# Sandwich layer on eight cores: three FFN column blocks tile by tile instead of two, with one f row buffer and another place for the second x1 buffer

### What is the reference?

```python
x = x + layernorm(s4(layernorm(x)))          # long convolution along the 4096 columns of a row
x = x + layernorm(ffn(layernorm(x)))         # x is (1, 8192, 4096)

def ffn(x):                                  # kernel (weight) is 4096 x 4096, float32
    base_out = x @ kernel + bias
    b = gate.shape[0]
    x_flat = x.reshape(b, -1, 4096)
    A_eff = einsum('bn,nri->bri', gate, lora_A)
    B_eff = einsum('bn,nor->bor', gate, lora_B)
    Ax = einsum('bri,bti->btr', A_eff, x_flat)
    delta = einsum('bor,btr->bto', B_eff, Ax) + (x_flat @ lora_A_shared.T) @ lora_B_shared.T
    return base_out + delta.reshape(base_out.shape)
```

### Which lines change?

Block 5 leaves the column-block phase and joins the tile-by-tile phase (`NF` is 5), so each tile there has 3 x 32 weight matmuls and 3 LoRA/bias matmuls, and only five blocks go to `f_scr` and back. Its weight gets a resident buffer, `w5`. There is room for it because `fr` has one buffer now, and the second `x1` buffer, `x1b`, lies where the first two tiles of `n2fm` lie. Tiles 0 and 1 of `x1` therefore both use `x1a`, and `x1b` is loaded first for tile 2, after TensorE is done with tiles 0 and 1. With one `fr`, the load of a tile's stored columns is issued after all four sums of the tile before it, and VectorE takes no PSUM bank of a tile into `fr` before that. The weights of block 5 are loaded through blocks 2 to 4 of the loading sequence, and those of block 6 in one go ahead of block 7's.

```diff
+NF = 5
+        n2fm = late.enter_context(nc.sbuf_tensor("n2fm", [P, TT * D], BF16))
+        late.close()
+        x1b = sb("x1b", [P, D])
+        n2rest = sb("n2rest", [P, (TT - 2) * D], BF16)
...
+        w5 = sb("w5", [P, 4 * D], BF16)
-        x1r = [sb(f"x1r{i}", [P, D]) for i in range(2)]
-        fr = [sb("fr0", [P, D])]
+        x1a = sb("x1a", [P, D])
-        fr.append(sb("fr1", [P, D]))
+        fr = sb("fr", [P, D])
...
+        x1buf = [0, 0, 1, 0, 1, 0, 1, 0]
+        x1use = [1, 2, 1, 3, 2, 4, 3, 5]
+        x1r = [x1a, x1b]
...                                              # sync engine
+            for k in range(2):
+                s.wait_ge(d_f0[k], 16 * 4)
+            for t2 in range(TT):
+                s.wait_ge(d_frow[t2], 16 * (NF - 1))
+            s.wait_ge(a_sqf, (NF - 1) * TT)
             load_f(0)
             for t2 in range(TT):
+                b = x1buf[t2]
                 for q in range(NQ):
                     s.wait_ge(v_y, NQ * t2 + q + 1)
                     s.dma_start(out=y_out[P * t2:P * t2 + P, 1024 * q:1024 * q + 1024],
-                                in_=x1r[t2 % 2][:, 1024 * q:1024 * q + 1024]).then_inc(d_yout[t2 % 2], 16)
-                if t2 + 2 < TT:
-                    load_f(t2 + 2)
-                    s.wait_ge(d_yout[t2 % 2], 16 * NQ * (t2 // 2 + 1))
-                    s.dma_start(out=x1r[t2 % 2][:, :], in_=x1_scr[P * (t2 + 2):P * (t2 + 3), :]).then_inc(d_x1in[t2 % 2], 16)
+                                in_=x1r[b][:, 1024 * q:1024 * q + 1024]).then_inc(d_yout[b], 16)
+                if t2 + 1 < TT:
+                    load_f(t2 + 1)
+                if t2 == 0:
+                    s.wait_ge(d_yout[0], 16 * NQ)
+                    load_x1(1)
+                    s.wait_ge(t_last, 2 * (8 - NF))
+                    load_x1(2)
+                elif t2 + 2 < TT:
+                    s.wait_ge(d_yout[b], 16 * NQ * x1use[t2])
+                    load_x1(t2 + 2)
...                                              # gpsimd engine, loads of weights
-            for kg in range(7 * FC):
+            for kg in range(6 * FC):
                 oc, f = kg // FC, kg % FC
+                if oc == NF and f == 0:
+                    for f6 in range(FC):
+                        g.dma_start(out=w6[:, 512 * f6:512 * f6 + 512],
+                                    in_=wk[P * f6:P * f6 + P, 512 * 6:512 * 7]).then_inc(d_w6[f6 // 8], 16)
...                                              # tensor engine
             for t2 in range(TT):
-                for half, wsrc in enumerate((w6, lbuf)):
-                    oc, n = 6 + half, 2 * t2 + half
+                for b, wsrc in enumerate((w5, w6, lbuf)):
+                    oc, n = NF + b, 3 * t2 + b
...                                              # vector engine
             for t2 in range(TT):
-                if t2 >= 2:
-                    v.wait_ge(v_y, NQ * (t2 - 1))
-                last_evac(t2, 0)
-                last_evac(t2, 1)
-                v.wait_ge(v_last, 2 * t2 + 2)
-                v.wait_ge(a_sql, 2 * t2 + 2)
+                if t2 >= 1:
+                    v.wait_ge(v_y, NQ * t2)
+                for b in range(3):
+                    last_evac(t2, b)
+                v.wait_ge(v_last, 3 * t2 + 3)
+                v.wait_ge(a_sql, 3 * t2 + 3)
```

More of the change, by code:

```diff
@@ L104, in build_nc @@
         lbuf = sb("lbuf", [P, 4 * D], BF16)
-        n2fm = sb("n2fm", [P, TT * D], BF16)
+        late = ExitStack()
+        n2fm = late.enter_context(nc.sbuf_tensor("n2fm", [P, TT * D], BF16))
+        late.close()
+        x1b = sb("x1b", [P, D])
+        n2rest = sb("n2rest", [P, (TT - 2) * D], BF16)
         epsc = sb("epsc", [P, 1])
@@ L199, in build_nc @@
         d_f0 = [sem("d_f00"), sem("d_f01")]
-        d_w6 = [sem(f"d_w6{i}") for i in range(4)]
-        d_x1in, d_fin, d_yout = ([sem(f"d_x1in{i}") for i in range(2)], [sem(f"d_fin{i}") for i in range(2)],
-                                 [sem(f"d_yout{i}") for i in range(2)])
+        d_w5, d_w6 = [sem(f"d_w5{i}") for i in range(4)], [sem(f"d_w6{i}") for i in range(4)]
+        d_fin = sem("d_fin")
+        d_x1in, d_yout = [sem("d_x1in0"), sem("d_x1in1")], [sem("d_yout0"), sem("d_yout1")]
         d_w = [sem(f"d_w{i}") for i in range(NW)]
@@ L322, in _ @@
                     s.dma_start(out=f_scr[P * t2:P * t2 + P, 0:512], in_=fst0[t2 % 2][:, :]).then_inc(d_f0[t2 % 2], 16)
-            for oc in range(1, 6):
+            for oc in range(1, NF):
                 for t2 in range(TT):
@@ L329, in _, with load_x1 @@
                                 in_=fst[:, 512 * t2:512 * t2 + 512]).then_inc(d_frow[t2], 16)
[L330 to L334, removed]
-            def load_f(t2):
-                s.wait_ge(d_frow[t2], 16 * 5)
-                s.dma_start(out=fr[t2 % 2][:, 0:3072], in_=f_scr[P * t2:P * t2 + P, 0:3072]).then_inc(d_fin[t2 % 2], 16)
+            def load_f(t2):
+                s.dma_start(out=fr[:, 0:512 * NF], in_=f_scr[P * t2:P * t2 + P, 0:512 * NF]).then_inc(d_fin, 16)
+            def load_x1(t2):
+                s.dma_start(out=x1r[x1buf[t2]][:, :], in_=x1_scr[P * t2:P * t2 + P, :]).then_inc(d_x1in[x1buf[t2]], 16)
+            for k in range(3):
+                s.wait_ge(d_x1out[k], 16 * ((TT - 1 - k) // 3 + 1))
+            load_x1(0)
             for k in range(2):
                 s.wait_ge(d_f0[k], 16 * 4)
+            for t2 in range(TT):
+                s.wait_ge(d_frow[t2], 16 * (NF - 1))
+            s.wait_ge(a_sqf, (NF - 1) * TT)
             load_f(0)
             for t2 in range(TT):
[L344 to L347, removed]
+                b = x1buf[t2]
                 for q in range(NQ):
@@ L350, in _ @@
                     s.dma_start(out=y_out[P * t2:P * t2 + P, 1024 * q:1024 * q + 1024],
-                                in_=x1r[t2 % 2][:, 1024 * q:1024 * q + 1024]).then_inc(d_yout[t2 % 2], 16)
-                if t2 + 2 < TT:
-                    load_f(t2 + 2)
-                    s.wait_ge(d_yout[t2 % 2], 16 * NQ * (t2 // 2 + 1))
-                    s.dma_start(out=x1r[t2 % 2][:, :], in_=x1_scr[P * (t2 + 2):P * (t2 + 3), :]).then_inc(d_x1in[t2 % 2], 16)
-            for k in range(2):
-                s.wait_ge(d_yout[k], 16 * NQ * TT // 2)
+                                in_=x1r[b][:, 1024 * q:1024 * q + 1024]).then_inc(d_yout[b], 16)
[9 more added lines that the diff above has]
+                    load_x1(t2 + 2)
+            s.wait_ge(d_yout[0], 16 * NQ * 5)
+            s.wait_ge(d_yout[1], 16 * NQ * 3)
         @block.gpsimd
@@ L368, in _ @@
                 g.dma_start(out=lbt[:, D * k:D * k + D], in_=lora_bt[P * k:P * k + P, :]).then_inc(d_lb, 16)
-            n6 = 0
-            for kg in range(7 * FC):
+            n5 = 0
+            for kg in range(6 * FC):
                 oc, f = kg // FC, kg % FC
+                if oc == NF and f == 0:
+                    for f6 in range(FC):
+                        g.dma_start(out=w6[:, 512 * f6:512 * f6 + 512],
+                                    in_=wk[P * f6:P * f6 + P, 512 * 6:512 * 7]).then_inc(d_w6[f6 // 8], 16)
                 if kg >= NW:
@@ L375, in _ @@
                     g.wait_ge(t_la, 4)
-                col0 = 512 * (oc if oc < 6 else 7)
+                col0 = 512 * (oc if oc < NF else 7)
                 g.dma_start(out=lbuf[:, 512 * f:512 * f + 512],
                             in_=wk[P * f:P * f + P, col0:col0 + 512]).then_inc(d_w[f], 16)
-                if 2 <= oc < 6 and f % 4 == 3:
-                    if n6 == 0:
+                if 2 <= oc < NF and f % 3 == 2 and n5 < FC:
+                    if n5 == 0:
                         for k in range(3):
@@ L386, in _ @@
                         g.wait_ge(a_sqf0, TT)
[L387 to L391, removed]
+                    for f5 in range(n5, min(n5 + (2 if f == 2 else 1), FC)):
+                        g.dma_start(out=w5[:, 512 * f5:512 * f5 + 512],
+                                    in_=wk[P * f5:P * f5 + P, 512 * 5:512 * 6]).then_inc(d_w5[f5 // 8], 16)
+                        n5 += 1
+            assert n5 == FC
         @block.tensor
@@ L596, in _ @@
             for t2 in range(TT):
-                for half, wsrc in enumerate((w6, lbuf)):
-                    oc, n = 6 + half, 2 * t2 + half
+                for b, wsrc in enumerate((w5, w6, lbuf)):
+                    oc, n = NF + b, 3 * t2 + b
                     if n < 8:
-                        t.wait_ge(v_f, 4 * TT + n + 1)
+                        t.wait_ge(v_f, (NF - 2) * TT + n + 1)
                     else:
@@ L603, in _ @@
                     for f in range(FC):
[L604 to L607, removed]
+                        if t2 == 0 and b < 2 and f % 8 == 0:
+                            t.wait_ge((d_w5, d_w6)[b][f // 8], 16 * 8)
+                        if t2 == 0 and b == 2:
+                            t.wait_ge(d_w[f], 16 * (NF + 1))
```

(39 more changed lines are left out.)

### What does the profiler show before the change?

The page is one execution under the profiler, slowest core; times in us unless marked ns, Lnnn a source line. Parts: engine busy times, 40 slices in busy tenths (PEclk is TensorE's granted clock), DMA queues, the critical chain, the costliest instruction groups (busy, mean ns, idle before and its releaser), DMA issues.

```text
span 792.7 us, 11159 instructions; the slowest of 8 cores (783.9 to 792.7 us)
## 1 busy us (share of the span) xinstructions
PE 634.4 (80%) x3767; PEld 339.8 (43%) x3767; DVE 292.3 (37%) x678; ACT 252.9 (32%) x443; POOL 142.0 (18%) x270
## 2 busy tenths in 40 slices
PE   0770525767888788889999999999999989999920
PEld 0750324635545555534444444444444433444410
DVE  3452468666788786300020020020020113454332
ACT  1040276466677766400020020020020113543332
POOL 1100000800000000067434442323233210000000
PEclk9995667889999999999999999999999998999975
DMA  7999423996336320369999998686699696999998
GB/s 192 182 150 152 116 106 133 174 248 175 136 107 227 121 113 9 134 93 156 162 209 156 127 184 105 77 172 80 85 267 188 99 226 175 308 284 308 290 299 332
DMA packets 60543, 135.91 MB, mean 171 GB/s; under 512 B 11876, under 2 KB 45094, under 8 KB 55334
## 3 DMA queue, kind: packets, MB, share of 16 engines
q0 software_dynamic: 42176, 42.48, 40.6%
q1 hardware_dynamic: 18312, 92.72, 36.4%
HBM read 131.49 MB, written 46.16 MB: 224 GB/s over the span
## 4 chain that ended last, share of the span: by engine, by line
PE 62%; DMA 16%; DVE 10%; issue 6%; ACT 3%; SPq 2%; DVEq 1%; POOL 0%; ACTq 0%; POOLq 0%
PE pffn L582 31%; DMA y<-x1r 8%; PE pff L519 7%; PE pffn L589 4%; PE pffn L608 4%; PE pconv L479 3%; DMA bias_scr<-blo 2%; DMA lbuf<-wk 2%; PE ptr L498 2%; DVE n2fm L744 2%; DVE ya L826 2%; DMA x1r<-x_scr 2%; ACT ya L982 1%; DMA gq<-gateq 1%; PE psq L415 1%
## 5 line engine op out<-in xcount | busy, mean ns | idle before, releaser
L582 PE MATMUL pffn<-lbuf,n2fm 128*128 128x512 bf16 x1120 | 242.5, 379 | 1.2 <-DVE fst L863 1.2
L377 POOL DMA_DIRECT2D lbuf<-wk x224 | 118.8, 582 | 479.6 <-PE pff L519 184.9
L582 PEld LDWEIGHTS pffn<-lbuf,n2fm 128*128 128x128 bf16 x1120 | 109.5, 98 | 133.6 <-issue 1.7
L883 DVE TENSOR_SCALAR_CACHE_REDUCE fst<-pffn 128x512 f32<-128x512 f32 x40 | 27.7, 692 | 258.5 <-PE pffn L593 258.1
L1010 ACT ACTIVATE fjunk<-fst 128x512 bf16<-128x512 f32 x40 | 25.2, 630 | 257.6 <-DVE fst L883 257.6
L608 PE MATMUL pffn<-lbuf,n2fm 128*128 128x512 bf16 x256 | 56.9, 380 | 4.5 <-DMA lbuf<-wk 4.5
L608 PE MATMUL pffn<-w,n2fm 128*128 128x512 bf16 x256 | 58.9, 390 | 0.0
L519 PE MATMUL pff<-lbuf,n2fm 128*128 128x512 bf16 x256 | 56.6, 379 | 1.1 <-DVE fst L863 1.1
L826 DVE SCALAR_TENSOR_TENSOR ya<-xb,ds,pconv 128x512 f32<-128x512 f32 x64 | 47.1, 737 | 19.5 <-PE pconv L479 13.3
L915 DVE TENSOR_TENSOR x1r<-fr,x1r 128x1024 f32<-128x1024 f32 x32 | 37.1, 1220 | 42.6 <-DMA x1r<-x_scr 36.7
L479 PE MATMUL pconv<-tb,n2fm 128*128 128x512 bf16 (+3 forms) x256 | 49.1, 317 | 0.1
(11 more groups left out here) (187 smaller groups left out, 607.5 us busy)
## 6 DMA issues: line engine op xcount, KB each, us to landing
lbuf<-wk POOLq DMA_DIRECT2D x224, 128.0 KB, 9.3
xb<-u SPq DMA_DIRECT2D x8, 2048.0 KB, 10.9
x_scr<-xb SPq DMA_DIRECT2D x8, 2048.0 KB, 7.5
x1r<-x_scr SPq DMA_DIRECT2D x8, 2048.0 KB, 12.1
y<-x1r SPq DMA_DIRECT2D x32, 512.0 KB, 13.4
f_scr<-fst SPq DMA_DIRECT2D x48, 256.0 KB, 7.2
fr<-f_scr SPq DMA_DIRECT2D x8, 1536.0 KB, 18.9
lbuf<-lora_a POOLq DMA_DIRECT2D x4, 1024.0 KB, 22.3
```

Of the source, the lines that this page charges most:

```text
L377: g.dma_start(out=lbuf[:, 512 * f:512 * f + 512], in_=wk[P * f:P * f + P, col0:col0 + 512]).then_inc(d_w[f], 16)
L582: i = t.matmul(out=pffn[t2][:, :], lhsT=fmcol(f, t2), rhs=lbuf[:, 512 * f:512 * f + 512], start=(f == 0), stop=False)
```

### How long did it take before?

| what | value |
|---|---|
| time, median of 3 | 794.6 us (791.89 to 797.23) |
| the profiled execution: its time, its span | 794.23 us, 792.7 us |
| TensorE busy | 634.4 us (80%) |
| VectorE, ScalarE, GpSimd busy | 292.3, 252.9, 142.0 us |
| chain that ended last | TensorE 62%, DMA 16%, VectorE 10%, issue 6%, ScalarE 3% |
| stretch 580 to 640 us | TensorE busy 60.00 us, DMA share 0.88, 187 GB/s |
| stretch 640 to 660 us | TensorE busy 15.46 us, granted clock 0.85, DMA share 0.75, 191 GB/s |
| stretch 720 to 740 us | TensorE busy 20.00 us, DMA share 1.00, 312 GB/s |
| stretch 760 to 793 us | TensorE busy 0.00 us, DMA share 0.92, 313 GB/s |

### What was predicted before the run?

The prediction took TensorE to bound the tile phase: from 579.83 us, 171.1 us of matmuls end at 751, then 9.7 us to the last sum, 5.1 to landing, 1.5 span to time, 1.5 late load: 769 us, range 763 to 784.

### Faster or slower?

Faster: a run takes 2.8% less time than it did.

| | before | after |
|---|---|---|
| time, median | 795.91 us (791.89 to 801.31, 4 runs) | 773.25 us (771.38 to 774.82, 4 runs) |
| ratio, 95% interval | | 0.972 (0.968 to 0.976) |
| profiled execution: time, span | 794.23 us, 792.7 us | 774.82 us, 773.3 us |
| end of the matmuls, slowest core | 758.2 us | 759.35 us |
| from there to the end of the span | 34.5 us | 13.95 us |

The kernel is 2.8% faster. The matmuls end where they ended; what went is the tail behind them. Some executions take 4 to 8% longer, with a lower granted clock on the cores of one die; the times in this document leave them out.

A forecast was written before the change was run, and what follows sets the result against it.

The forecast's parts named there:

- TensorE would bind again: Tile phase: three groups of 33 matmuls, 21.4 us per tile for 5.25 MB, 245 GB/s, below what the DMA engines carried.
- The single f buffer: Tile phase: each f load, issued after the previous tile's last sum, lands in 10 to 12 us; ScalarE needs it after about 15.
- the other case: Tile phase: f loads still land after 18.9 us, a tile takes 25 us instead of 21.4, the end comes at about 795 us.
- TensorE ends at 751: Tile phase: starts at 579.83 us, 24 matmul groups take 171.1 us, so the matmuls end at 751 us.
- from the last matmul to the last sum: End of the last tile: from first evacuation after the last matmul to the last sum 9.7 us, giving 761 us.
- to the last landing: End of the kernel: the last y stores land 5.1 us after the last is issued, giving 766 us.
- from span to time: Whole execution: the time stands 1.5 us above the profiled span, giving 767.5 us.
- a late load: Tile phase: 1.5 us added for a late load in some tile, such as the second x1 behind the first y.

### Why was the prediction right, and what it missed?

**Main cause.** The changed kernel is faster because the tile-by-tile phase got enough matmul time per tile to hide its transfers. Before, it had 14.3 us of matmuls for 5.5 MB per tile; the DMA engines were full (share 1.00, 312 GB/s) and ran on for 34.5 us behind the last matmul. Now it has 21.4 us for 5.25 MB, runs at 252 to 254 GB/s, and the tail is 13.95 us, while the matmuls end within 1.2 us of where they did. The runs show it from both sides: with 12 MB of y stores left out the kernel before fell from 796.5 to 773.4 us, all of the gain, and the changed kernel with the same cut stayed at 773.4 us. That it is not the bytes saved was shown by putting 4.5 MB of traffic back into the changed kernel, a little more than the change had saved: 768.6 us, within 1.3 us of two runs that lose the same wait for weights (below) without more traffic.

**The forecast that TensorE would bind again: right.** The prediction set 21.4 us of matmuls against 5.25 MB per tile and made that 245 GB/s, below what the engines had carried. It took a MB of 1024 KB for one of 10^6 bytes, which the page's GB/s count; in those the same sum gives 257 GB/s. 252 to 254 were measured, at a DMA share of 0.87. The group of 33 matmuls took the 7.13 us forecast.

**The single f buffer, named as the weak point: right in its numbers.** The prediction expected a load of stored columns to take 10 to 12 us to landing against about 15 us of room; 10.1 to 12.1 us were measured, and ScalarE never waited for it. It also gave the price of the other case, 18.9 us to landing. How near that is: with 0.5 MB more per tile the load took 12.9 to 14.7 us and began to show, by 0.9 us at the end.

**The step that failed: "TensorE ends at 751".** The prediction added 24 groups without a gap to the end of the column blocks at 579.83 us. On the slowest core they began at 581.37 and ended at 759.35 us. 1.5 us of the 8.4 us difference are the later start, which differs from core to core (576.2 to 582.3 us). The other 6.9 us were lost in tile 0: its first two groups ended at 595.62 us and the next two at 616.80, 21.2 us instead of 14.3. Of that, 3.7 us were waits for the last four weight slices of block 7. Most of the remaining 3.2 us went to the lower clock behind the waits: the 37 matmuls from 605.87 us on took 10.9 us, where 37 at full clock are 8.0 us. The granted clock was 0.50, the lower of the two levels, from 606 to 610 us. The Trainium skill, "TensorE: Matmul & The Clock Gate", section "Part 1: The HAM clock gate (the "warmup" mystery)", gives 1.2 GHz as the clock of an idle engine; the trace agrees on this core. The four cores that waited 2.4 us or less kept 1.00.

The sum put this wait at nothing, without a reason. The kernel before has it at the same place: a wait of 4.5 us for block 7's last slices, and its 16 groups, from 636.68 us on, ended at 758.2 us where 16 x 7.13 us end at 750.8. Its chain of waits shows the load, and its timeline the last matmul:

```profile
638.07 17.00 DMA lbuf<-wk
```

```profile
757.85 0.38 PE L610 MATMUL pffn<-bstk,axb 98*128 98x512 bf16 x1
```

There block 7 was the second group of tile 0, and its last slice took 17.0 us to land. The change made it the third group, 7 us later, but put the 32 loads of block 6 ahead of block 7's into the last column block, and the last slices now took up to 24.3 us on the slowest core. The wait goes away when those 32 loads are issued one block earlier (768.05 us), and also when only the first load of stored columns is held until the slices are in (767.25 us).

**The rest of the sum held.** 9.9 us from the last matmul to the last sum (9.7 forecast), 4.1 us to the last landing (5.1), 1.5 us from span to time (1.5). The 1.5 us kept for a late load were meant for the second `x1`, which nobody waited for; the late load was a weight. With the wait taken away the kernel takes 767.3 to 768.1 us, where the sum without that allowance said 767.5: the mechanism was right, and most of the miss of 4 us is this one term.

### What carries over to other kernels?

Where a streaming stage follows a stage bound by compute, compare bytes per tile with compute time per tile: if the DMA engines are full in the one and have room in the other, move compute into the stage that streams. Here it was enough to go from 14.3 to 21.4 us of matmuls per tile; a fourth block was not tried. Then look at the seam: loads for the new stage pile up with the last loads of the old one, and a slice that TensorE needs next waits among bulk that has time, and a wait that the old kernel had there does not go by itself. Issue the bulk earlier, or hold back what isn't needed yet; a one-line change of order gave 5 us here.

### What did the runs show of the hardware?

Weight slices that are converted on the way (float32 to bf16, 256 KB read and 128 KB landed each) fill the DMA engines at half the rate that the page shows for plain loads and stores: from 530 to 580 us the changed kernel has a DMA share of 1.15 (shares above 1.00 occur in this view) at 159 GB/s, where the tile phase before had 1.00 at 312 GB/s. The page counts what lands: GpSimd's queue moved 42.48 MB in all, and its 256 slices alone would be 67.1 MB by what is read. So by an estimate from these rows the slices are read at about twice 159 GB/s, no slower than the plain transfers move. With 64 slices in one block, the slices issued from 560 us on took a median of 21.6 us to land, against 3.7 us with block 6's loads issued a block earlier.

Holding back one load of 1.25 MB on the sync engine's queue let slices on GpSimd's queue land earlier: the slowest of the last four took 15.5 to 20.6 us over the 8 cores instead of 20.4 to 24.6. The Trainium skill, "DMA: Bandwidth & Descriptors", section "Issuing engines are not separate DMA queues", says that transfers of all issuing engines run on the same 16 DMA engines and interleave; these runs agree.
